# VectorE's slot-number intermediates in PSUM, and four more single-row fetches on ScalarE

**Profiler page.** One profiled execution on the slowest core, in us unless ns is written; L12 is line 12 of the kernel. 1 busy time (PEld: TensorE's weight loads), 2 busy tenths in 40 slices (PEclk: granted clock), 3 DMA queues, 4 the chain that ended last, 5 costly groups with the idle time before them and its releaser, 6 DMA issues.

```text
span 50.7 us, 1487 instructions
## 1 busy us (share of the span) xinstructions
PE 45.6 (90%) x427; PEld 33.0 (65%) x427; DVE 34.8 (69%) x126; ACT 23.6 (46%) x68; POOL 30.5 (60%) x38
## 2 busy tenths in 40 slices
PE   0999999689999999999999999999999889989810
PEld 0333355456978667797798797895788458949700
DVE  2039969499977199999049979959707974968630
ACT  0194020797379707733633733641660645286400
POOL 4147777777777777777777777777777772000000
PEclk9999999999999999999999999999999999999998
DMA  0499722332222241223222222321332112100000
GB/s 0 55 169 380 228 15 14 16 14 15 26 16 14 16 16 19 20 16 22 30 14 16 13 17 15 17 14 11 19 28 15 14 14 21 8 0 0 0 0 13
DMA packets 2408, 1.71 MB, mean 34 GB/s; under 512 B 1264, under 2 KB 2144, under 8 KB 2400
## 3 DMA queue, kind: packets, MB, share of 16 engines
q0 software_dynamic: 992, 0.56, 19.4%
q10 hardware_dynamic: 496, 0.56, 4.1%
q1 hardware_dynamic: 912, 0.51, 4.0%
HBM read 1.61 MB, written 0.01 MB: 32 GB/s over the span
## 4 chain that ended last, share of the span: by engine, by line
PE 74%; DVE 8%; ACT 7%; issue 3%; ACTq 3%
PE psH L905 17%; PE psF L871 10%; PE psH L918 8%; PE psH L920 6%; PE psX L893 6%; PE psF L876 5%; PE psH L931 5%; PE psX L959 5%; ACTq L448 3%; PE psH L852 3%; ACT hot L405 3%; PE psId L852 2%; PE psId L959 2%; ACT h L426 2%; PE psH L939 2%
## 5 line engine op out<-in xcount | busy, mean ns | idle before, releaser
L376 POOL DMA_INDIRECT Z<-user_rec,ridx x16 | 15.5, 969 | 6.4 <-issue 4.6
L376 POOL DMA_INDIRECT Z<-item_rec,ridx x15 | 14.2, 944 | 4.6 <-issue 4.6
L905 PE MATMUL psH<-XT,w_sb 101*128 101x256 f32 (+1 forms) x36 | 9.1, 376 | 0.3 <-ACT XT L417 0.2
L426 ACT ACTIVATE h<-psH,facts_sb 128x256 f32<-128x256 f32 (+1 forms) x8 | 3.7, 459 | 8.4 <-PE psH L920 8.4
L871 PE MATMUL psF<-part,hot 125*128 125x100 bf16 x96 | 7.2, 208 | 0.1
L905 PEld LDWEIGHTS psH<-XT,w_sb 101*128 101x128 f32 x36 | 5.9, 190 | 2.1 <-issue 1.7
L670 DVE TENSOR_SCALAR h<-psH,facts_sb 128x256 f32<-128x256 f32 (+1 forms) x8 | 3.6, 451 | 5.2 <-PE psH L905 4.9
L959 PE MATMUL psX<-still 128*128 128x512 bf16 x16 | 6.0, 544 | 1.2 <-DVE still L511 1.2
L871 PEld LDWEIGHTS psF<-part,hot 125*128 125x128 bf16 x96 | 5.6, 101 | 1.1 <-ACT part L458 0.3
L421 ACT ACTIVATE h<-psH,facts_sb 128x256 f32<-128x256 f32 (+1 forms) x10 | 4.5, 451 | 2.3 <-PE psH L905 2.3
L876 PE MATMUL psF<-part,hot 124*128 124x53 bf16 x96 | 5.2, 188 | 0.0
(11 more groups left out here) (108 smaller groups left out, 71.4 us busy)
## 6 DMA issues: line engine op xcount, KB each, us to landing
Z<-item_rec SPq DMA_DIRECT2D x96, 0.1 KB
Z<-item_rec ACTq DMA_DIRECT2D x32, 0.1 KB
w_sb<-weights ACTq DMA_DIRECT2D x1, 352.0 KB, 4.5
emap<-spread SPq DMA_DIRECT2D x1, 256.0 KB, 3.5
Z<-user_rec,ridx POOLq DMA_INDIRECT x16, 3.3
Z<-item_rec,ridx POOLq DMA_INDIRECT x15, 2.8
tab<-tables ACTq DMA_DIRECT2D x1, 153.0 KB, 3.1
slot_sb<-slots SPq DMA_DIRECT2D x1, 128.5 KB, 2.5
```

What stands on the lines that cost most here:

```text
L376: pool.indirect_dma_start(out=Z[:, t, at:at + run], out_offset=None, in_=table, in_offset=bass.IndirectOffsetOnAxis(ap=ridx[:, f, t:t + 1] ...
L426: nc.scalar.activation(h2[:, tokens(g)], h2_ps(g)[:, 0:SIZES[g] * P], ACT.Relu, bias=par[:, PB2:PB2 + 1]).then_inc(h2_ready, 1)
L905: nc.tensor.matmul(psH1[c][:, 0:SIZES[g] * P], w1s[:, c * P:(c + 1) * P], XT[:, tokens(g)], start=True, stop=True).then_inc(h1_done, 1)
```

**Starting point.**

| what | value |
|---|---|
| time, median of 3 | 57.96 us (52.55 to 59.7) |
| the profiled execution: time | 52.55 us |
| the profiled execution: span | 50.7 us |
| its granted TensorE clock, mean | 0.995 |
| busy: TensorE matmul / VectorE / ScalarE / GpSimd | 45.6 / 34.8 / 23.6 / 30.5 us |
| chain that ended last: TensorE / VectorE / ScalarE / ScalarE's queue | 74% / 8% / 7% / 3% |

**Reference program.**

```python
feat = zeros((b, NUM_FEATURES))                  # one-hot of all nine features
for idx, v in zip(ids, VOCABS):                  # 12500, 6250, 10, 3, 100, 50, 1000, 24, 5
    feat = feat.at[rows, off + idx[:, 0]].set(1.0); off += v
feat = feat.at[:, NUM_FEATURES - 1].set(price[:, 0] / 1000.0)
logit_dense = feat @ w_dense + b_dense
logit_fm = 0.5 * sum(square(feat @ fm_v) - square(feat) @ square(fm_v), axis=1)
deep_in = concatenate([t[i[:, 0]] for t, i in zip(tables, ids)] + [price], axis=1)
h = relu(deep_in @ W1 + b1)                      # 101 -> 256
h = relu(h @ W2 + b2)                            # 256 -> 128
h = relu(h @ W3 + b3)                            # 128 -> 64
return logit_dense + logit_fm + (h @ Wo + bo)[:, 0]
```

**Modification.** Four of VectorE's intermediates move from SBUF to PSUM banks that are used later for the spread ids; the block number and the final product stay in SBUF. ScalarE fetches 36 of the 128 single rows, SyncE 92. The first five of ScalarE's fetches stand ahead of the copy that makes the tables' first part, and SyncE reads its addresses 23 at a time.

```diff
--- before.py
+++ after.py
@@ -70,11 +70,11 @@
 
 ROW_LOADS = [2 * n - (g == ROWS_GROUP) for g, n in enumerate(SIZES)]
 
-SP_LOADED = 16
-ACT_LOADED = (8, 16, 8)
-
-ACT_ROWS = 32
-ACT_TURN = [(5, 4), (9, 5), (14, 5), (19, 5), (24, 5), (29, 3)]
+SP_LOADED = 23
+ACT_LOADED = (8, 16, 12)
+
+ACT_ROWS = 36
+ACT_TURN = [(5, 3), (8, 6), (14, 6), (20, 6), (26, 5), (31, 5)]
 
 FLAG_GROUP = 4
 
@@ -195,11 +195,7 @@
         anyout = sb("anyout", [P, 1])
         flag = sb("flag", [1, 1], i32)
 
-        sneg = sb("sneg", [P, PAIR * P])
-        ssum = sb("ssum", [P, PAIR * P])
-        sclip = sb("sclip", [P, PAIR * P], i32)
         shigh = sb("shigh", [P, PAIR * P], i32)
-        sline = sb("sline", [P, PAIR * P])
         s16 = sb("s16", [P, PAIR * P], fp16)
         hot = sb("hot", [P, TILES, CHUNKS, P], bf16)
 
@@ -248,6 +244,9 @@
         psH3 = ps("psH3", [P, 512])
         psId = ps("psId", [P, 512])
         psY = psH3[:, P:P + TILES]
+        sneg, ssum = (psH2[:, k * PAIR * P:(k + 1) * PAIR * P] for k in range(2))
+        sclip = psH3[:, 0:PAIR * P].bitcast(i32)
+        sline = psH3[:, PAIR * P:2 * PAIR * P]
         psTurned = psF[1][0:1, 0:P]
         psH2Last = psF[(GROUPS - LONE) % 2]
         psLone = (psId[:, 0:H3], psF[(GROUPS - 1) % 2][:, 0:H3])
@@ -447,9 +446,9 @@
                 for p in range(first, first + n):
                     act.dma_start(row_room(p), item_row(places[p])).then_inc(act_rows_in, 16)
 
+            fetch_rows(0, 5)
             act.wait_ge(tab_summed, 2)
             nc.scalar.copy(part[0][:, :], tab[:, :]).then_inc(part_ready, 1)
-            fetch_rows(0, 5)
             one_hot(1)
             act.wait_ge(rest_ready, 1)
             nc.scalar.copy(part[1][:, :], rest[0][:, :]).then_inc(part_ready, 1)
```

**Forecast.** The prediction took the start to be bound by a VectorE and ScalarE chain that TensorE waits for. From 57.96 us it took 0.8, most of a 0.9 us gain, for 57.2 us, between 51.5 and 59.2.

**After the run.** New time over old: 1.2008, so slower.

The changed kernel took 63.09 us as the median of four executions (62.91 to 63.32), the kernel before 55.26 us beside it (52.55 to 59.7). The ratio is 1.2008, with a 95% interval from 1.1918 to 1.2097: slower by a fifth. The kernel before spread from 52.5 to 62.7 us in all its executions of this study, so the ratios set only undisturbed executions against each other. The changed kernel's profiled execution took 62.91 us, with a span of 60.9 us, where that of before took 52.55 and 50.7.

A forecast was written before the change was run, and what follows sets the result against it.

The forecast's parts named there:

- SyncE issues four fetches fewer and ScalarE four more, in stretches where it waits anyway: Single-row fetch queues: four issues move from SyncE to ScalarE, where ScalarE waits for TensorE anyway; no cost was given.
- GpSimd keeps the start's gain from the end: Last item fetch, issued at 39.9, lands after 3.1 us; in an execution like the profiled one the end moves only 0.1 to 0.4.
- The gain at the start: First lookups come 0.9 to 1.0 us earlier, as five row fetches fill ScalarE's idle stretch before the tables' first part.
- the 0.3 us that was allowed: VectorE's six slot steps, 2.74 us: allowance of 0.3 us either way for changed fixed cost with results in PSUM.
- The slower way that the prediction named: Every slot step about 0.2 us longer in PSUM, ScalarE's issues delaying second-layer results: about 59.2; slower by over 2%: 0.19.
- Most of the 0.9 us: Start's gain expected mostly to reach the end in longer executions, if TensorE lags and gathers land with time to spare.
- that sum: Median forecast from the longer executions: 57.96 less 0.8 is about 57.2 us.

**Why the prediction was wrong.**

The prediction was 57.2 us, within 2% of before as the likeliest outcome, with a range of 51.5 to 59.2. The kernel took 63.09 us, a ratio of 1.2008.

**The main cause.** SyncE loads the byte numbers of each batch of single-row fetches into its registers first. Three of its four loads start at a byte offset in the row of byte numbers that does not divide by 16, and take 4.94 us each. So the loads took 16.9 us in place of 7.3, the last group's transpose started 8.1 us later, and the work behind it, at half the clock, took 2.1 us more. With the batches cut as 20, 24, 24 and 24, and nothing else altered, so that all start at multiples of 16 bytes, the changed kernel took 52.83 us, with loads of 1.40 and 1.68 us. With the batches of the kernel before moved by 4 bytes, at the same count of 16, its loads of 16 went from 1.23 to 3.53 us and it took 64.70 us in its one execution. By these loads an address costs (4.94 - 3.53) / 7 = 0.20 us where the start is off, and (1.68 - 1.40) / 4 = 0.07 us where start and count both fit. Three addresses over a multiple of four also fit 0.2 us each (2.04 for 23 against 1.40 for 20, both from byte 144), and 15 from byte 128 took longer, 1.58 us, than 16 from that byte, 1.17. Why such a load is slow is not shown. The Trainium skill (Runtime: NRT & Kernel Launch, section "Instruction fetch mechanics") gives about 200 ns for each register, even in bulk, for the register loads that the runtime puts ahead of a kernel. The loads here are the kernel's own and read SBUF. Those whose start is off come to the same 0.20 us for a further address; those that fit are three times quicker, and there the measurement decides.

**The step that failed** is the sentence that SyncE issues four fetches fewer and ScalarE four more, in stretches where it waits anyway. It counted fetches and put the loads between them, which the recut batches changed, at nothing. The queue has two costs, 0.32 us for a fetch and a load for each batch, and four fetches fewer (1.3 us) stand against 9.5 us more in loads (16.9 against 7.3). The prediction also did not ask how much the queue could lose. In the kernel before the issue of the last single row started at 43.3 us. With the 1.15 us from there to the landing and the 0.35 us from the landing to the transpose, both as in the changed kernel, the transpose could run at about 44.8, an estimate, and it ran at 44.87. SyncE had about 0.1 us to spare, so nearly every microsecond lost in its queue moved the end. That the lower clock behind the wait would add 2.1 us was not foreseen either.

**GpSimd keeps the start's gain from the end.** That TensorE would come to wait for gathers from GpSimd's queue was right in its mechanism, as far as the traces show. With the row fetches put back, lookups 0.57 us earlier gave a ratio of 0.9968 (0.9925 to 1.0011), and in the profiled execution TensorE stood 1.4 us for a gather; in the changed kernel it stood 1.42 us at the same place. The place was off: the wait fell on the sixth group's transposes, which ran at 36.5 us, and not on those of the first lone tile, at 43.1 in the kernel before. One gather there took 3.5 us to land where the prediction used 3.1 for the last one; at 3.1 TensorE would still have stood about 1.0 us, an estimate. Why that gather landed late is not shown.

**The gain at the start** was put at 0.9 to 1.0 us and came to 0.56. The first one-hot on ScalarE came 1.17 us earlier, not 1.4. The six slot steps, four of them writing to PSUM, took 0.41 us longer, a little over the 0.3 us that was allowed, and the copy ahead of the one-hot started at 7.66 us in place of 7.25, where the forecast had left it. The sign, clip and line steps lengthened by 0.13 to 0.14 us, and the two-tensor step that writes PSUM did not. The Trainium skill (VectorE: DVE Perf Modes, section "The perf-mode tier table" and, in it, "Why PSUM operands drop a tier") says that a float32 instruction with one tensor runs at twice the rate in SBUF and at the single rate with an operand in PSUM, and that one with two float32 tensors has the single rate in either; these four durations agree. The shift, 0.50 us with its input in SBUF and 0.48 with it in PSUM, shows no such rate to lose.

**The slower way that the prediction named** was PSUM and ScalarE's extra issues, at 59.2 us. With PSUM, the early fetches and ScalarE's four extra fetches all in place, and only SyncE's batches cut otherwise, the kernel took 52.83 us; the row fetches alone, without PSUM and early fetches, took 62.74. So that was not the way it went.

**The median.** Most of the 0.9 us was forecast to arrive in the longer executions of the kernel before, which made 57.2 out of 57.96. No run here tests that sum. SyncE's queue ended last in every execution profiled with the batches of 23, and with the row fetches put back all ten executions lay between 52.39 and 54.01 us, none of them as long as those that the sum was made for. The 57.96 was the middle of three executions of the kernel before; a fourth took 52.56 us.

**What to carry to other kernels.**

Where an engine's queue fetches rows at addresses that it loads into registers, price the loads like the fetches, start every batch of 4-byte addresses at a multiple of 16 bytes, and make its count a multiple of four (15 addresses took longer than 16 from the same byte). Before the work of a queue is recut, read its last landing against the instruction that waits for it: a queue of small issues that no busy column shows may be 0.1 us from setting the end. When the end then slips, look at the granted clock of the tail, as TensorE may give back a part of the time again: here 2.1 us on top of 8.1.

**What the runs showed of the hardware that was not expected.**

- A register load of 24 addresses from an offset in its row that divides by 32 took 1.68 us, loads of 23 from bytes 236, 328 and 420 took 4.94 us each. Byte 328 divides by 8 and was as slow as the others, and a load of 20 from byte 144, which divides by 16 and not by 32, took 1.40 us.
- A load of 15 addresses took 1.58 us and one of 16 from the same byte 1.17.
- Three VectorE steps on 128x256 elements took 0.13 to 0.14 us longer when their output, or input and output, lay in PSUM.
- TensorE ran no matmul from 45.7 to 52.97 us, the granted clock fell to 0.50 in that wait, and the 7.93 us to the end took 2.1 us more than the same work at 0.96 and at 0.99 (5.83 and 5.87 us) in two other kernels.
